# A fused retention block: Ln and Exp on ScalarE for the inverse square roots, one Silu phase, quantising on VectorE, and new orders

**Trace summary.** The page is one execution under the profiler, slowest core; times in us unless marked ns, Lnnn a source line. Parts: engine busy times, 40 slices in busy tenths (PEclk is TensorE's granted clock), DMA queues, the critical chain, the costliest instruction groups (busy, mean ns, idle before and its releaser), DMA issues.

```text
span 93.9 us, 2293 instructions; the slowest of 8 cores (93.0 to 93.9 us)
## 1 busy us (share of the span) xinstructions
PE 75.6 (80%) x840; PEld 60.1 (64%) x840; DVE 55.7 (59%) x161; ACT 47.6 (51%) x127; POOL 62.6 (67%) x78
## 2 busy tenths in 40 slices
PE   5994895368997999999995999999699739975330
PEld 5984782347895997878792887897466527531100
DVE  0055795906499683566328458765577485787830
ACT  5004622274646646769383394795776614645210
POOL 1777889244743000762999958999999999996500
PEclk9999999999999999999999999999999996699755
DMA  0698775669995000000000000000000011022031
GB/s 2 106 288 193 187 244 116 142 142 230 326 285 241 24 0 0 7 0 0 10 0 0 7 0 0 10 0 0 0 7 0 0 56 56 0 85 69 30 106 56
DMA packets 4075, 7.10 MB, mean 76 GB/s; under 512 B 736, under 2 KB 3040, under 8 KB 3936
## 3 DMA queue, kind: packets, MB, share of 16 engines
q1 hardware_dynamic: 3680, 5.91, 22.5%
q0 software_dynamic: 384, 1.05, 4.9%
HBM read 5.91 MB, written 1.05 MB: 74 GB/s over the span
## 4 chain that ended last, share of the span: by engine, by line
PE 47%; POOL 18%; DMA 11%; issue 8%; DVE 7%; ACT 4%; POOLq 0%; DVEq 0%
PE bank_o L733 6%; POOL h L341 5%; DMA h<-in_table,ids_sb 5%; PE bank_qk L625 5%; PE bank_s L685 5%; DMA wg_sb<-in_w_g 5%; PE bank_qkt L663 4%; PE bank_y L707 3%; PE bank_s L651 3%; POOL y_rstd L375 3%; PE bank_y L696 3%; PE bank_qk L630 3%; POOL h L397 2%; PE bank_s L640 2%; POOL yg L391 2%
## 5 line engine op out<-in xcount | busy, mean ns | idle before, releaser
L375 POOL TENSOR_TENSOR y_rstd<-y_var,half_neg 128x8 f32<-128x8 f32 x8 | 13.4, 1682 | 2.2 <-DVE y_var L512 2.2
L359 POOL TENSOR_SCALAR_AFFINE_SELECT sT<-sT 128x512 f32<-128x512 f32 x8 | 5.1, 635 | 11.4 <-ACT sT L834 11.4
L354 POOL TENSOR_TENSOR qk_rot<-rot_cos,rot_sin 128x512 f32<-128x512 f32 x8 | 10.2, 1278 | 3.2 <-DVE rot_sin L487 3.2
L341 POOL DMA_INDIRECT h<-in_table,ids_sb x8 | 8.4, 1045 | 3.5 <-DMA ids_sb<-in_ids 1.8
L764 PE MATMUL bank_qkt<-zeros 128*128 128x128 f32 x50 | 8.7, 349 | 2.4 <-DMA ident<-in_ident 1.3
L764 PEld LDWEIGHTS bank_qkt<-zeros 128*128 128x128 f32 x50 | 8.3, 260 | 2.6 <-DMA ident<-in_ident 1.5
L733 PE MATMUL bank_o<-wo_sb,zT 128*128 128x257 f32 x32 | 9.3, 417 | 0.4 <-DVE zT L524 0.3
L815 ACT ACTIVATE xhat<-h,shift_sb,rstd_sb 128x256 f32<-128x256 f32 x8 | 4.8, 602 | 8.0 <-DVE shift_sb L472 8.0
L859 ACT COPY rstd_wide<-y_rstd 128x256 f32<-128x256 f32 x8 | 3.2, 406 | 9.4 <-POOL y_rstd L375 9.4
L495 DVE TENSOR_TENSOR sT<-bank_s,causal 128x256 f32<-128x256 f32 x16 | 6.0, 417 | 2.6 <-PE bank_s L685 2.5
L733 PEld LDWEIGHTS bank_o<-wo_sb,zT 128*128 128x128 f32 x32 | 6.0, 210 | 1.6 <-issue 0.9
(11 more groups left out here) (93 smaller groups left out, 203.7 us busy)
## 6 DMA issues: line engine op xcount, KB each, us to landing
rot_sb<-in_rot_t SPq DMA_DIRECT2D x1, 1536.0 KB, 12.4
out<-res SPq DMA_DIRECT2D x8, 128.0 KB, 1.7
w_sb<-in_w_qkv SPq DMA_DIRECT2D x3, 256.0 KB, 4.5
rot_sb<-in_rot_t SPq DMA_DIRECT2D x2, 384.0 KB, 4.9
rot_sb<-in_rot_t SPq DMA_DIRECT2D x1, 768.0 KB, 7.8
wg_sb<-in_w_g SPq DMA_DIRECT2D x1, 256.0 KB, 4.3
wo_sb<-in_w_o SPq DMA_DIRECT2D x1, 256.0 KB, 8.4
rhs_sb<-in_rhs SPq DMA_DIRECT2D x1, 256.0 KB, 8.7
```

The lines of the kernel that those rows point to most:

```text
L341: pool.indirect_dma_start(h0[:, t, :], None, table, bass.IndirectOffsetOnAxis(ap=ids_sb[:, t:t + 1], axis=0))\
L354: nc.gpsimd.tensor_tensor(qk_rot[:, t % QK_RING, :], rot_cos[:, t % RING, :], rot_sin[:, t % RING, :], ALU.add).then_inc(rot_added, 1)
L375: nc.gpsimd.tensor_tensor(y_rstd[:, t % RING, :], y_var[:, t % RING, :], half_neg[:, :], ALU.pow)\
```

**Old kernel.**

- time, median of 3 runs: 96.57 us (96.55 to 96.76)
- the profiled execution's own time: 95.75 us
- its span, slowest core: 93.9 us (8 cores: 93.0 to 93.9)
- PE busy: 75.6 us (80%)
- DVE busy: 55.7 us (59%)
- ACT busy: 47.6 us (51%)
- POOL busy: 62.6 us (67%)
- chain that ended last: PE 47%, POOL 18%, DMA 11%, issue 8%, DVE 7%, ACT 4%

**Task.**

```python
h = concat([token_table[ids], category_table[ids]], -1)            # 1024 x 256
x = layernorm(h)
Q, K = xpos(x @ W_Q), xpos_down(x @ W_K);  V = x @ W_V             # 8 heads of 32
Y  = ((Q @ K.T) * decay_and_causal_mask) @ V                       # per head
Yn = (Y - mean(Y)) / sqrt(var(Y) + 1e-5) * gn_weight + gn_bias     # mean and var per head
gate = x @ W_G;  gate = gate * sigmoid(gate)
h = h + (gate * Yn) @ W_O
z = layernorm(h)
q, s = int8_rows(z);  qr, sr = int8_columns(rhs)                   # absmax scales, round
out = h + (q @ qr) * s * sr
```

**Patch.** The inverse square roots of all three normalisations become two ScalarE steps, Ln (with the epsilon as bias) and Exp (scale -0.5). For y, the variance product takes a 128x128 matrix that averages within a head and writes variances already spread over 128x256 in the right half of bank_y; spread, read_variance, widen_rstd, weigh_y, bias_gate and GpSimd's power and gate product are gone. VectorE instead makes (y * weight) * rstd and (that + bias) * gate, each in two halves, reading y itself from bank_y, so recall and retain of the next tile wait for it. Silu's table is loaded once before the 8 gates and the table of Ln and Exp again after them. VectorE quantises, and copies its half of the masked scores in one instruction instead of two. Five more warm-up products stand behind project_qk 0. The V weights are loaded later, and one more constant is loaded. All orders are new.

```diff
 ORDER tensor:
-        warm_up 8  warm_up 9  warm_up 10  project_qk 0  project_qk_rest 0  project_v 0  transpose_x 1  project_qk 1
...
+        warm_up 8  warm_up 9  warm_up 10  project_qk 0  warm_up 100  project_qk_rest 0  warm_up 101  warm_up 102
+        warm_up 103  warm_up 104  transpose_x 1  project_v 0  project_qk 1  transpose_x 2  project_qk_rest 1
+        project_v 1  transpose_x 3  transpose_qk 0  project_v 2  project_qk 2  scores 0  project_qk_rest 2
+        transpose_qk 1  transpose_x 4  gate_product 0  project_v 3  gate_product 1  project_qk 3  gate_product 2
+        update 0  transpose_x 5  transpose_qk 2  gate_product 3  transpose_x 6  project_qk_rest 3  gate_product 4
+        retain 0  transpose_x 7  gate_product 5  project_qk 4  gate_product 6  project_qk_rest 4  transpose_qk 3
+        gate_product 7  variance 0  update 1  scores 1  project_qk 5  project_qk_rest 5  transpose_qk 4  scores 2
+        update 2  recall 1  retain 1  update 3  scores 3  variance 1  project_qk 6  project_qk_rest 6  project_v 4
...
 ORDER scalar:
+        rstd1 4  copy_scores 0  load_silu 0  gate 0  normalise1 5  normalise1 6  gate 1  split_high 4  copy_qk 1
+        normalise1 7  gate 2  split_high 5  gate 3  split_high 6  gate 4  split_high 7  square_y 0  copy_v 3  gate 5
+        copy_qk 2  gate 6  copy_qk 3  gate 7  load_logs 0  copy_scores 1  log_variance 0  y_rstd 0  copy_qk 4
+        copy_scores 2  square_y 1  copy_scores 3  log_variance 1  y_rstd 1  copy_v 4  square_y 2  copy_scores 4
...
 GpSimd:
-                nc.gpsimd.tensor_tensor(rstd1_sb[:, a:b], var1[:, a:b], half_neg[:, 0:b - a], ALU.pow)\
-                nc.gpsimd.tensor_tensor(y_rstd[:, t % RING, :], y_var[:, t % RING, :], half_neg[:, :], ALU.pow)\
-                nc.gpsimd.tensor_tensor(rstd2_sb[:, a:b], var2[:, a:b], half_neg[:, 0:b - a], ALU.pow)\
-                nc.gpsimd.tensor_tensor(yg[:, t % RING, :].rearrange("p (g n) -> p g n", n=P), yw[:, t % RING, :, :],
-                                        gates[:, t // 2, :, t % 2, :], ALU.mult).then_inc(yg_done, 1)
 VectorE:
             def scale_y(t):
-                nc.vector.tensor_tensor(yn[:, t % RING, :], yg[:, t % RING, :], ps_rstd, ALU.mult).then_inc(yn_done, 1)
+                dve.wait_ge(y_rstd_done, t + 1)
+                for g in range(HG):
+                    nc.vector.scalar_tensor_tensor(yn[:, t % RING, g, :], bank_y[:, g * P:g * P + P], gn_sb[:, g:g + 1],
+                                                   y_rstd[:, t % RING, g, :], ALU.mult, ALU.mult).then_inc(yn_done, 1)
+            def gate_y(t):
+                for g in range(HG):
+                    dve.wait_ge(yn_done, 2 * t + g + 1)
+                    ins = nc.vector.scalar_tensor_tensor(zT[:, t % RING, g, :], yn[:, t % RING, g, :],
+                                                         gn_sb[:, HG + g:HG + g + 1], gates[:, t // 2, g, t % 2, :],
+                                                         ALU.add, ALU.mult)
+            def quantise(t):
+                nc.vector.tensor_scalar(q_big[:, t % RING, :], h2c[:, t, :], c_inv[:, t:t + 1], ROUND,
+                                        ALU.mult, ALU.add).then_inc(q_done, 1)
 TensorE:
             def bank_y_read():
-                after(yw_done, issued["retain"])
-                after(yn_done, issued["spread"])
+                after(yn_done, 2 * issued["variance"])
             def recall(t):
                 bank_y_read()
+                after(yn_done, 2 * t)
             def retain(t):
                 bank_y_read()
+                after(yn_done, 2 * t)
             def variance(t):
-                for g in range(HG):
-                    ins = pe.matmul(ps_var[:, g * HPG:g * HPG + HPG], y2[:, t % RING, g * P:g * P + P],
-                                    cols_sb[:, 2 * HG:], start=True, stop=True)
+                pe.matmul(ps_var, head_mean[:, :], y2[:, t % RING, :], start=True, stop=True).then_inc(var_done, 1)
 ScalarE:
+            def log_variance(t):
+                act.wait_ge(var_done, t + 1)
+                nc.scalar.activation(ln_var[:, t % RING, :], ps_var, ACT.Ln, bias=eps_col[:, :]).then_inc(ln_done, 1)
+            def y_rstd_step(t):
+                act.wait_ge(ln_done, t + 1)
+                after(yn_done, 2 * (t - RING + 1))
+                nc.scalar.activation(y_rstd[:, t % RING, :, :].rearrange("p g n -> p (g n)"), ln_var[:, t % RING, :],
+                                     ACT.Exp, scale=-0.5).then_inc(y_rstd_done, 1)
```

More of the change, by code:

```diff
@@ L48 @@
[L48 to L57, removed]
@@ L58 @@
-        output 7  transpose_q 6  ffn 5  ffn 6  transpose_q 7  ffn 7""",
-    "vector": """
[L60 to L75, removed]
@@ L76 @@
-    "scalar": """
[L77 to L89, removed]
@@ new lines @@
+        gate_product 7  variance 0  update 1  scores 1  project_qk 5  project_qk_rest 5  transpose_qk 4  scores 2
+        update 2  recall 1  retain 1  update 3  scores 3  variance 1  project_qk 6  project_qk_rest 6  project_v 4
+        recall 2  retain 2  update 4  scores 4  variance 2  project_qk 7  transpose_qk 5  output 0  recall 3
+        retain 3  project_v 5  variance 3  output 1  transpose_qk 6  scores 5  recall 4  retain 4  update 5
+        project_qk_rest 7  variance 4  project_v 6  output 2  scores 6  recall 5  update 6  retain 5  output 3
@@ new lines @@
+        variance 5  project_v 7  output 4  transpose_q 0  recall 6  retain 6  transpose_q 1  transpose_qk 7
+        return_rhs 0  scores 7  variance 6  ffn 0  output 5  transpose_q 2  ffn 1  recall 7  retain 7  ffn 2
+        output 6  transpose_q 3  variance 7  ffn 3  transpose_q 4  transpose_q 5  ffn 4  output 7  transpose_q 6
+        ffn 5  ffn 6  transpose_q 7  ffn 7""",
+    "vector": """
+        split_weights 0  stats1 0  aggregate1 0  shift1 0  stats1 1  centre_v 0  aggregate1 1  stats1 2  split_low 0
+        stats1 3  aggregate1 2  shift1 1  aggregate1 3  split_weights 1  rotate 0  shift1 2  split_low 1  stats1 4
+        aggregate1 4  stats1 5  stats1 6  aggregate1 5  split_low 2  rotate 1  aggregate1 6  stats1 7  split_low 3
+        shift1 3  aggregate1 7  shift1 4  copy_masked 0  rotate 2  split_low 4  split_low 5  split_low 6  rotate 3
+        split_low 7  add_state 0  rotate 4  centre_o 0  add_state 1  copy_masked 1  scale_y 0  add_state 2
+        copy_masked 2  rotate 5  gate_y 0  add_state 3  copy_masked 3  scale_y 1  rotate 6  gate_y 1  add_state 4
+        scale_y 2  copy_masked 4  gate_y 2  residual 0  quantise_rhs 0  row_maximum 0  scale_y 3  row_scale 0
+        residual 1  row_maximum 1  copy_masked 5  add_state 5  row_inverse 0  row_scale 1  gate_y 3  rotate 7
+        scale_y 4  residual 2  copy_masked 6  add_state 6  row_maximum 2  quantise 0  gate_y 4  row_scale 2
+        residual 3  row_inverse 1  row_maximum 3  scale2 0  scale_y 5  row_inverse 2  quantise 1  row_scale 3
+        row_inverse 3  gate_y 5  residual 4  quantise 2  copy_masked 7  scale2 1  quantise 3  row_maximum 4
+        dequantise 0  row_scale 4  scale_y 6  residual 5  dequantise 1  gate_y 6  row_inverse 4  row_maximum 5
+        dequantise 2  row_scale 5  quantise 4  residual 6  row_inverse 5  row_maximum 6  dequantise 3  row_scale 6
+        quantise 5  scale_y 7  scale2 2  gate_y 7  row_inverse 6  quantise 6  dequantise 4  residual 7
+        row_maximum 7  dequantise 5  row_scale 7  scale2 3  row_inverse 7  quantise 7  dequantise 6  scale2 4
+        add_result 6  dequantise 7  add_result 7""",
@@ new lines @@
+    "scalar": """
+        high_weights 0  log_var1 0  rstd1 0  normalise1 0  split_high 0  log_var1 1  high_weights 1  rstd1 1
+        log_var1 2  normalise1 1  rstd1 2  split_high 1  normalise1 2  copy_v 0  high_weights 2  split_high 2
+        normalise1 3  log_var1 3  copy_v 1  rstd1 3  split_high 3  copy_qk 0  copy_v 2  log_var1 4  normalise1 4
+        rstd1 4  copy_scores 0  load_silu 0  gate 0  normalise1 5  normalise1 6  gate 1  split_high 4  copy_qk 1
+        normalise1 7  gate 2  split_high 5  gate 3  split_high 6  gate 4  split_high 7  square_y 0  copy_v 3  gate 5
+        copy_qk 2  gate 6  copy_qk 3  gate 7  load_logs 0  copy_scores 1  log_variance 0  y_rstd 0  copy_qk 4
+        copy_scores 2  square_y 1  copy_scores 3  log_variance 1  y_rstd 1  copy_v 4  square_y 2  copy_scores 4
+        log_variance 2  y_rstd 2  square_y 3  copy_qk 5  copy_v 5  log_variance 3  y_rstd 3  copy_qk 6
+        copy_scores 5  sum_squares 0  square_y 4  log_variance 4  y_rstd 4  copy_v 6  sum_squares 1  copy_scores 6
+        square_y 5  sum_squares 2  log_var2 0  log_variance 5  rstd2 0  y_rstd 5  sum_squares 3  log_var2 1
+        rhs_rows 0  copy_q 0  copy_v 7  square_y 6  copy_q 1  copy_qk 7  fetch_rhs 0  rstd2 1  sum_squares 4
+        copy_scores 7  log_variance 6  y_rstd 6  copy_q 2  square_y 7  sum_squares 5  log_var2 2  copy_q 3  rstd2 2
+        log_variance 7  y_rstd 7  sum_squares 6  copy_q 4  log_var2 3  copy_q 5  copy_q 6  sum_squares 7  rstd2 3
```

(134 more changed lines are left out.)

64 lines of the change are left out of this document (7 added, 57 removed).

**Forecast.** GpSimd's queue bounded the late stage; afterwards TensorE and VectorE would set the end. Gains of 3.3 and 2.6 us, about 6 together, less perhaps 1 us for quantising, net 5 us: 91.5 us predicted, range 88.0 to 95.5.

**Effect.** Faster: a run takes 4.4% less time than it did.

The changed kernel takes 92.24 us (median of 4 runs, 91.84 to 93.09) against 96.60 us beside it: a ratio of 0.956, 95% interval 0.945 to 0.967. The profiled execution took 91.84 us, its slowest core spanned 90.1 us, the fastest 86.5; before, all cores lay between 93.0 and 93.9 us. Some executions run longer as a whole, with one die's cores at a lower clock than the other's, and the ratios compare the other executions only.

The account below looks back on a forecast made before the run.

Parts of the forecast that it names:

- GpSimd's queue as the limit of the late stage: From 66.48 to 77.14 us, GpSimd, full with powers and gate products, holds the chain of waits; the change removes both.
- The end of the queue's stretch: From 65.9 us to the last output product: 12.4 us of TensorE work where 15.7 us pass, 3.3 us to win.
- the slow case: Loop rounds through bank_y stretched to 6.5 us: seven from about 37 us end at 82.5 us, time 98 us.
- The last output product comes 6 us forward: Late stage: 3.3 us from GpSimd's queue and 2.6 us from TensorE's variance work together bring it about 6 us forward.
- TensorE's saving: Variance product of y: 0.44 us instead of about 0.77 with spreading, 0.33 us less for 8 tiles, 2.6 us.
- The charge for quantising on VectorE: Eight steps of about 0.35 us move to VectorE, 2.8 us in all, perhaps 1 us of it in the tail.
- The rival, the loop through bank_y: Recall to scaling follow one another before the next tile, at least 3.3 us a tile; chance of slower 0.09.
- Rounds of 4 to 4.5 us: Expected time per tile of the loop through bank_y, staying beside TensorE's work.

**Why the prediction was right in its mechanism and its size, and where its steps were off.**

**The main cause.** The 4.4 us come from taking the power off GpSimd. In the kernel before, that power of 128x8 values (1.68 us a tile) stood between the variance of y and its scaling, in a queue busy 19.5 of 20 us from 60 to 80 us. With the power alone turned into a product (0.20 us) and everything else of the old kernel kept, it took 91.09 us against 96.59; with such a power put back into the changed kernel, and waited for, it took 98.19 us against 92.24. The prediction named GpSimd's queue as the limit of the late stage, and that held.

**The end of the queue's stretch was misread.** The prediction took the output product in the chain at 81.66 us for the last one and counted 12 us behind it. It was the last but one; the last began at 83.92 us, off the chain's printed pieces, and 10.0 us follow it. Counted to there, 18.0 us pass from 65.9 us on, with 14.3 us of TensorE's work: 3.7 us to win, where the prediction had 3.3. The same slip is in its sum for the slow case, where 82.5 and 12 us and the 2.7 us between span and time make 97.2 us and not 98.

**"The last output product comes 6 us forward" held on the two cores with an undisturbed clock only.** It came 6.3 us forward on core 7 (83.56 to 77.22 us) and 2.7 us on core 1 (83.92 to 81.23 us). The sum assumed that TensorE would reach the first output product no later than before, and asked nothing of the new start. There VectorE's list has the centring of the V weights ahead of the low part of tile 0 (what float32 leaves beside its high part), which TensorE needs next, and their load is now later. VectorE's first step on them, in the kernel before on core 1 and in the changed kernel on cores 1 and 7:

```profile
5.67 0.69 DVE L429 TENSOR_REDUCE wv_mean<-w_sb 128x16 f32<-128x512 f32 x1 [4.62 <-DMA w_sb<-in_w_qkv]
...
14.11 0.69 DVE L385 TENSOR_REDUCE wv_mean<-w_sb 128x16 f32<-128x512 f32 x1 [3.60 <-DMA w_sb<-in_w_qkv]
...
12.54 0.69 DVE L385 TENSOR_REDUCE wv_mean<-w_sb 128x16 f32<-128x512 f32 x1 [2.27 <-DMA w_sb<-in_w_qkv]
```

TensorE stood idle 2.1 to 3.1 us for that low part, began the product with it at 15.1 to 16.9 us (12.8 to 13.4 before), and six of eight cores were at 1.2 GHz for part of 10 to 22 us. Core 1 began that product 1.6 us behind core 7 and reached the first output product 4.0 us behind it. It had the lower clock from 12 to 22 us, which core 7 never had, so the further 2.5 us go with the clock; no run takes them apart. The load order alone is not the cause: with the V weights loaded first the kernel took 91.93 us, no different from 92.24, again with one late core at the lower clock. What makes a core late at the start stays open.

**TensorE's saving was sized about right.** The prediction had 0.44 us a tile for the new variance product against 0.77 us for the old one and the spreading, 2.6 us less in all. The new product's busy time is 5.1 us, the old ones' 4.2 + 3.4 us: 2.5 us less. Busy times overlap with the next product's; from start to start the new one took 0.43 us in one tile (from 56.18 us) and the old two 0.65 us (from 62.04 us), which would be 1.8 us in all, an estimate. It doesn't show in TensorE's total (75.6 and 75.5 us), as 2.0 us more of zero products and slower projections of q and k (18.0 instead of 15.9 us, at the lower clock) fill it up.

**The charge for quantising on VectorE was not borne out.** The prediction put down 1 us against it. The step takes 0.42 us there and 0.51 us on ScalarE before, and VectorE computes the row's scale just ahead of it. With the step back on ScalarE the kernel took 94.51 us, and the stretch from the first to the last output product grew from 28.0 to 28.9 us. So the move cost nothing that shows and perhaps gained; the new place in ScalarE's order was chosen by hand and may hold part of the difference. Part of what does fill VectorE late is scaling and gating in two halves: 0.35 and 0.38 us a half, 1.46 us a tile, where two whole operations took 0.42 + 0.52 us.

**The rival, the loop through bank_y, stayed beside TensorE's work, but narrowly.** In that loop the next tile's y waits until this tile's has been squared, averaged, taken through Ln and Exp and scaled. Rounds of 4 to 4.5 us were expected. Recall began on core 1 at

```profile
44.79 0.64 PE L657 MATMUL bank_y<-qkT,state_sum 32*32 32x128 f32 x16
49.44 0.64 PE L657 MATMUL bank_y<-qkT,state_sum 32*32 32x128 f32 x16
54.23 0.64 PE L657 MATMUL bank_y<-qkT,state_sum 32*32 32x128 f32 x16
58.67 0.64 PE L657 MATMUL bank_y<-qkT,state_sum 32*32 32x128 f32 x16
63.32 0.64 PE L657 MATMUL bank_y<-qkT,state_sum 32*32 32x128 f32 x16
67.89 0.64 PE L657 MATMUL bank_y<-qkT,state_sum 32*32 32x128 f32 x16
74.51 0.64 PE L657 MATMUL bank_y<-qkT,state_sum 32*32 32x128 f32 x16
```

that is rounds of 4.4 to 4.8 us with TensorE full, and a last one of 6.6 us with TensorE no longer full. Lengthened by a power that was waited for, the loop did become the limit.

**The total.** 91.5 us were predicted and 92.24 measured. That the numbers lie so close is in part luck, as two errors met: probably too much charged to VectorE, nothing to the start. On core 1 the stretch from the first to the last output product gave 2.3 us, the one behind it 1.1, the start 0.4; on core 7 the start alone gave 4.5 and the whole span 6.9.

**Against the single edit.** The old kernel without the power (91.09 us) and the whole change (92.24 us) have overlapping intervals (0.936 to 0.957 and 0.945 to 0.967). So nothing here shows that the rest of the redesign, for all its moves, brought time beyond the power's. Its stretch from the first to the last output product is longer (28.0 against 26.2 us), but TensorE has more of its work there (25.3 against 24.5 us busy), so this doesn't show that a part of it costs time; the parts were not tried one by one.

**The tables.** The Trainium skill, in "ScalarE: Activation LUTs", section "Table sets: the hidden batching unit", lists one set that holds both exp and ln and advises batching calls by set. The changed kernel does that around its eight gates, and the trace has three loads of 1283 ns, as that page's section "What ACT_TABLE_LOAD costs" gives it. The page adds some 1.38 us of drain to every switch; this trace shows none: the load behind the gates starts at 40.99 us, 0.02 us after the last gate has ended, and the next copy at 42.28 us.

```profile
40.99 1.28 ACT L839 ACT_TABLE_LOAD   x1
42.28 0.59 ACT L795 COPY sT<-bank_s 128x512 f32<-128x512 f32 x1
```

**What to carry to other kernels.**

When one engine's list is full late in the kernel, change its dearest operation alone into a cheap one and time that first: here this one word was worth as much as the whole redesign. On several cores, compare the core that is slowest with the fastest at a few marks (first and last product of a stage), since a change that wins on every core in the middle can lose it on one core at the start. Before moving a load later, look in each engine's ordered list for what stands behind its first reader; here that made TensorE wait 2 to 3 us, though moving the load back brought no time that could be told from noise.

**What the runs showed of the hardware.**

- A GpSimd power of 128x8 float32 takes 1.64 to 1.81 us, a product of the same shape 0.20 us (one of eight 0.35 us); powers of 1 and 2 columns took 0.56 to 0.58 and 0.71 to 0.72 us. ScalarE's Ln and Exp over 128x256 take 0.48 and 0.42 us.
- The clock fell on some cores and not on others of the same execution. Products of zeros put into one idle stretch of TensorE removed the fall that followed it (no core under 0.98 from 10 to 15 us, three at 0.66 to 0.70 without them) and left the fall after 15 us, which all eight cores then had. Where a core was at the lower clock, 14 such products held its next real product back 2.2 us. Both kernels with more of them were slower (93.48 and 94.88 us; 93.55 us), in part through data that came later.
- Late in the kernel the cores run the same timeline, shifted: the stretch from the first to the last output product was 28.0 us on cores that stood 4 us apart.
- VectorE's form with two tensors and a scalar takes 0.35 us for 128x128 (scaling y) and 0.47 to 0.48 us for 128x256 (the second normalisation's input, dequantising): in two halves it costs 0.69 us, about half as much again. The form with two tensors takes 0.42 us for 128x256.
